# Edge stage of a two-layer graph network: one register load per word, one-hots built ahead, low parts of h on GpSimd

### What does this kernel compute?

```python
def _L0_gnn_ref(x, edge_index, W, b, diffusion_weights):      # x: 1024 x 512, 16384 edges
    h = x @ W + b
    row, col = (edge_index[0], edge_index[1])
    adj = jnp.zeros((N, N), dtype=h.dtype)
    adj = adj.at[row, col].set(1.0)
    adj = adj.at[col, row].set(1.0)
    adj = adj + jnp.eye(N, dtype=h.dtype)
    adj = adj / jnp.maximum(adj.sum(axis=1, keepdims=True), 1.0)
    out = diffusion_weights[0] * h
    cur = h
    for i in range(3):
        cur = adj @ cur
        out = out + diffusion_weights[i + 1] * cur
    return jax.nn.relu(out)

x = x + _L0_gnn_ref(_layernorm(x), edge_index, ...)
x = x + _L0_ffn_ref(_layernorm(x)[None], ...)[0]     # 64 experts, 6 per token
x = x + _L1_gnn_ref(_layernorm(x), ..., edge_index)  # sums over the same edges
x = x + _L1_ffn_ref(_layernorm(x)[None], ...)[0]     # 8 experts, 1 per token
```

### What was edited?

Five things change. TensorE loads one word of bank numbers for each 8 chunks, four chunks before its first use, in place of 8 words for each 64 chunks; the first word of a half is loaded ahead of the wait for the banks. The low parts of h are computed by GpSimd. The ring of source one-hots leaves xnT, which the products of h read, for free space in the tile that holds the weights; so heads and the first 8 chunks' one-hots are built between the evacuations of h, and ScalarE builds its first two there also. The preparation of the edges (transposes and block counts, now one compare and one reduction for 7 blocks) is placed before the products of h. Expert weights 0 and 1 are loaded after the edge stage.

```diff
+            for i in range(NT):
+                pool.wait_ge(h_hi, i + 1)
+                pool.tensor_tensor(cur0_lo[:, i, :], xn[:, i, :], cur0_hi[:, i, :].bitcast(F32), ALU.subtract).then_inc(h_lo, 1)
...
-            sp.wait_ge(h_done, NT)
+            sp.wait_ge(m_done, 2)
...
-            for b in range(1, NT):
-                link(v.tensor_scalar(pick, blk, float(b), None, ALU.is_lt))
-                link(v.tensor_reduce(small[:, 8 + b:9 + b], pick, X, ALU.add))
-            v.memset(zerob, 0.0).then_inc(pairf_ready, 1)
+            link(v.tensor_tensor(before_b, blk.unsqueeze(1).broadcast_to([P, NT - 1, P]),
+                                 iota[:, 1:NT].unsqueeze(2).broadcast_to([P, NT - 1, P]), ALU.is_lt))
+            v.tensor_reduce(small[:, 9:16], before_b.bitcast(F32), X, ALU.add).then_inc(pairf_ready, 1)
...
-            for i in range(4):
+            free_units = range(OHB - NT)
+            dst_onehots(0)
+            for i in range(2):
                 evacuate_h(i)
-            dst_onehots(0)
-            evacuate_h(4)
+            dst_onehots(1)
...
+            for i in range(2, 4):
+                evacuate_h(i)
+            heads(0)
+            for i in range(4, NT - 1):
+                evacuate_h(i)
+            chunks(0, 0, free_units)
+            evacuate_h(NT - 1)
             ve.wait_ge(h_evac, NT)
             ve.sem_inc(banks_free, 1)
+            chunks(0, 0, range(OHB - NT, OHB))
+            for lo, hi in ((1, 2), (2, 4), (4, EC // OHB)):
+                with ve.Fori(lo, hi) as g:
+                    chunks(0, g, range(OHB))
+                if lo < 4:
+                    dst_onehots(1 + lo)
...
             with pe.Fori(0, 2) as h:
+                word = word_of(0)
                 pe.wait_ge(banks_free, h * 2 + 1)
...
                 for c in range(EC):
-                    if c % GROUP == 0:
-                        _, group_words = nc.values_load_multi_w_load_instructions(
-                            words[0:1, c // RING:(c + GROUP) // RING], engines=[mybir.EngineType.PE], min_val=0, max_val=8 ** RING - 1)
+                    if c % RING == RING // 2 and c + RING < EC:
+                        next_word = word_of(c // RING + 1)
+                    if c % RING == 0 and c:
+                        word = next_word
...
-                    bank = (group_words[c % GROUP // RING] // 8 ** (c % RING)) % 8
+                    bank = (word // 8 ** (c % RING)) % 8
```

More of the change, by code:

```diff
@@ L22 @@
 EC = NE // P
-GROUP = 64
 OHB = 16
@@ L134, in build @@
         xnT_words = xnT[:].rearrange("p k n -> p (k n)")
-        ohs = xnT_words.bitcast(BF16).rearrange("p (b n) -> p b n", b=OHB)
+        ohs = ring[:].rearrange("p u n -> p (u n)")[:, KD * D:KD * D + OHB * 256].bitcast(BF16).rearrange("p (b n) -> p b n", b=OHB)
+        before_b = mT[:, 1, 0:(NT - 1) * P].rearrange("p (b n) -> p b n", n=P)
         ohx = zone[:, 19456:19968].bitcast(BF16).rearrange("p (b n) -> p b n", b=NT)
@@ L589, in _, with split_h @@
             evac_transposes(0)
-            sc.wait_ge(ld_bc, 64)
-            for i in range(NT + 1):
+            def split_h(i):
                 if i < NT:
@@ L598, in _ @@
                     nc.scalar.activation(xn[:, i - 1, :], xn[:, i - 1, :], ACT.Copy, scale=dwb[:, 0:1]).then_inc(h_term, 1)
-            sc.wait_ge(src_ready, 1)
             squares = [0]
@@ L608, in square @@
                 squares[0] += 1
-                return sq.bitcast(F32), squares[0]
+                return h, c, sq.bitcast(F32), squares[0]
             def onehot(h, c, sq, n):
@@ L618, in onehot @@
                 nc.scalar.activation(ohs[:, slot % OHB, :], sq, ACT.Relu, bias=1.0, scale=-2.0).then_inc(oh_act, 1)
+            sc.wait_ge(ld_bc, 64)
+            sc.wait_ge(src_ready, 1)
+            turns = [[c for c in range(EC) if c % OHB in ACT_TURNS[h]] for h in range(2)]
+            early = [c for c in turns[0] if NT + c <= OHB]
+            for i in range(2):
+                split_h(i)
+            first = [square(0, c) for c in early]
+            for sq in first:
+                onehot(*sq)
+            for i in range(2, NT + 1):
+                split_h(i)
             for h in range(2):
-                turns = [c for c in range(EC) if c % OHB in ACT_TURNS[h]]
-                ahead = square(h, turns[0])
-                for c, later in zip(turns, turns[1:] + [None]):
+                left = [c for c in turns[h] if h or c not in early]
+                ahead = square(h, left[0])
+                for later in left[1:] + [None]:
                     now = ahead
@@ L626, in _ @@
                         ahead = square(h, later)
-                    onehot(h, c, *now)
+                    onehot(*now)
                 sc.wait_ge(m_done, h + 1)
@@ L802, in _ @@
             edges_to_float()
-            v.tensor_scalar(diag, ident[:], blk[:, 0:1], None, ALU.mult)
-            for b in range(1, NT):
-                link(v.tensor_scalar(pick, blk, float(b), None, ALU.is_lt))
-                link(v.tensor_reduce(small[:, 8 + b:9 + b], pick, X, ALU.add))
-            v.memset(zerob, 0.0).then_inc(pairf_ready, 1)
+            v.memset(zerob, 0.0)
+            v.tensor_scalar(diag, ident[:], blk[:, 0:1], None, ALU.mult).then_inc(pairf_ready, 1)
+            link(v.tensor_tensor(before_b, blk.unsqueeze(1).broadcast_to([P, NT - 1, P]),
+                                 iota[:, 1:NT].unsqueeze(2).broadcast_to([P, NT - 1, P]), ALU.is_lt))
+            v.tensor_reduce(small[:, 9:16], before_b.bitcast(F32), X, ALU.add).then_inc(pairf_ready, 1)
             ve.wait_ge(cols_done, 1)
@@ L826, in evacuate_h @@
                 v.tensor_tensor(xn[:, i, :], ps[:, H_BANKS[i % 4], :], b0b[:], ALU.add).then_inc(h_evac, 1)
[L827 to L832, removed]
             v.tensor_scalar(edge_n, edge_f[:, 0, :], -1.0, None, ALU.mult).then_inc(src_ready, 1)
@@ L849, in dst_onehots, with onehot_src, heads, chunks @@
                                 dloc[:, c].unsqueeze(2).broadcast_to([P, DST_BATCH, P]), ALU.is_equal).then_inc(ohd_ready, 1)
-            for i in range(4):
+            def onehot_src(u, h, s_):
+                v.tensor_scalar(ohs[:, u, :], iota[:, h * 512:(h + 1) * 512], s_, None, ALU.is_equal).then_inc(oh_ready, 1)
+            def heads(h):
+                for b in range(1, NT):
+                    if h:
+                        ve.wait_ge(oh_used, OHS + HEAD)
+                    else:
+                        v.tensor_scalar(ohx[:, b, :], iota[:, 0:P], edge_x[:, 1, b:b + 1], None, ALU.is_equal)
+                    onehot_src(b, h, edge_x[:, 0, b:b + 1])
+            def chunks(h, g, units):
+                for u in units:
+                    if u % 4 == 0 and units is not free_units:
+                        ve.wait_ge(oh_used, g * OHB + (u + 4 + NT - OHB + HEAD + h * (OHS + HEAD)))
+                    if u not in ACT_TURNS[h]:
+                        onehot_src((NT + u) % OHB, h, edge_f[:, 0, bass.ds(g * OHB + u, 1)])
+            free_units = range(OHB - NT)
+            dst_onehots(0)
+            for i in range(2):
                 evacuate_h(i)
-            dst_onehots(0)
-            evacuate_h(4)
+            dst_onehots(1)
             ve.wait_ge(x_done, 1)
@@ L861, in _ @@
             link(v.scalar_tensor_tensor(x_dst, x_own, float(8 * N), x_dst, ALU.mult, ALU.add))
-            evacuate_h(5)
-            dst_onehots(1)
-            for i in range(6, NT):
+            for i in range(2, 4):
                 evacuate_h(i)
+            heads(0)
[3 more added lines that the diff above has]
+            evacuate_h(NT - 1)
             ve.wait_ge(h_evac, NT)
             ve.sem_inc(banks_free, 1)
-            split_h(NT - 1)
-            def onehot_src(u, h, s_):
-                v.tensor_scalar(ohs[:, u, :], iota[:, h * 512:(h + 1) * 512], s_, None, ALU.is_equal).then_inc(oh_ready, 1)
-            for h in range(2):
[L876 to L892, removed]
+            chunks(0, 0, range(OHB - NT, OHB))
[4 more added lines that the diff above has]
+                    dst_onehots(1 + lo)
+            for h in range(2):
+                if h:
+                    heads(1)
+                    with ve.Fori(0, EC // OHB) as g:
+                        chunks(1, g, range(OHB))
                 ve.wait_ge(m_done, h + 1)
@@ L1202, in _ @@
                 transpose_rows(0, i)
+            pe.wait_ge(pairf_ready, 1)
+            for t in range(2):
+                t_.transpose(ps[:, 5, t * P:(t + 1) * P], pair_f[:, t, :], ident[:])
+            mm(ps[:, 6, 0:P], onesf, diag, True, True)
+            pe.wait_ge(pairf_ready, 2)
+            mm(ps[:, 6, P:P + NT - 1], onesf, small[:, 9:16], True, True).then_inc(cols_done, 1)
             pe.wait_ge(ld_w0, 16)
@@ L1211, in _ @@
                 last.then_inc(h_done, 1)
[L1212 to L1219, removed]
+                if i == 2:
                     pe.wait_ge(on_ready, 1)
@@ L1232, in _, with word_of @@
             pe.wait_ge(words_ready, 1)
```

(3 more changed lines are left out.)

### What does the profiler show before the change?

How to read it: one execution, slowest core, us unless ns; L and a number is a source line. 1 busy time by engine, 2 the same in 40 slices (tenths; PEclk the granted TensorE clock), 3 DMA queues, 4 the chain that set the end, 5 groups by cost and what they waited for, 6 DMA issues and landing times.

```text
span 1074.4 us, 16414 instructions
## 1 busy us (share of the span) xinstructions
PE 937.0 (87%) x4692; PEld 615.7 (57%) x4693; DVE 426.9 (40%) x951; ACT 203.5 (19%) x393; POOL 205.7 (19%) x267
## 2 busy tenths in 40 slices
PE   4977789999999989899999899899963889999991
PEld 2422258778644465576776677577641336847870
DVE  5877652556593212221122211221214884422112
ACT  2377652001200001111111111111110111110110
POOL 1000000000037601111112211211217870020003
PEclk9988886999899989899999999999995999999996
DMA  8999940011414447897779998998875550056975
GB/s 324 396 385 386 386 167 1 1 36 43 157 73 190 176 128 264 317 379 272 256 248 337 380 343 273 367 351 300 310 268 155 166 152 1 1 196 243 366 272 176
DMA packets 74322, 248.20 MB, mean 231 GB/s; under 512 B 13071, under 2 KB 13711, under 8 KB 64416
## 3 DMA queue, kind: packets, MB, share of 16 engines
q1 hardware_dynamic: 53584, 200.08, 51.2%
q0 software_dynamic: 18816, 44.05, 12.2%
q10 hardware_dynamic: 1872, 3.41, 0.8%
HBM read 164.94 MB, written 83.36 MB: 231 GB/s over the span
## 4 chain that ended last, share of the span: by engine, by line
PE 76%; DVE 9%; DMA 7%; issue 6%; POOL 1%; ACT 1%; DVEq 0%; POOLq 0%; SPq 0%; ACTq 0%
PE ps L1184 62%; PE ps L1230 5%; PE ps L1362 4%; DMA ring<-in_we 2%; DVE xres L1099 2%; PE ps L1266 2%; DMA zone<-sorted_in 2%; DVE xnT L873 2%; PE ps L1364 1%; PE ps L1195 1%; DMA zone<-slot_out,gki 1%; DMA xres<-in_x 1%; DVE zone L1015 1%; POOL zone L553 1%; DVE stats L767 1%
## 5 line engine op out<-in xcount | busy, mean ns | idle before, releaser
L1184 PE MATMUL ps<-zone 128*128 128x128 f32 (+4 forms) x1200 | 221.3, 373 | 26.8 <-DVE zone L793 14.7
L1184 PEld LDWEIGHTS ps<-zone 128*128 128x128 f32 (+1 forms) x1200 | 147.8, 178 | 85.9 <-issue 73.4
L517 POOL DMA_DIRECT2D slot_out<-xnT x128 | 73.7, 576 | 356.4 <-ACT xnT L576 349.2
L1026 DVE TENSOR_TENSOR zone<-zone,ps 128x256 f32<-128x256 f32 (+1 forms) x49 | 23.0, 470 | 220.4 <-ACT zone L664 220.4
L1184 PE MATMUL ps<-ring,zone 128*64 128x256 f32 (+1 forms) x568 | 105.5, 437 | 4.9 <-DVE zone L1015 3.2
L510 POOL DMA_INDIRECT slot_in<-xn,dki x48 | 47.7, 995 | 320.2 <-issue 320.2
L1184 PE MATMUL ps<-zone,ring 128*128 128x128 f32 (+1 forms) x704 | 101.1, 304 | 2.6 <-DMA ring<-in_we 1.4
L1184 PEld LDWEIGHTS ps<-zone,ring 128*128 128x128 f32 x704 | 97.7, 197 | 6.5 <-issue 6.1
L1015 DVE COPY zone<-ps 128x512 f32<-128x512 f32 (+1 forms) x77 | 58.0, 753 | 87.7 <-PE ps L1362 48.8
L576 ACT ACTIVATE xnT<-ps 128x512 f32<-128x512 f32 (+1 forms) x109 | 59.2, 543 | 176.9 <-PE ps L1184 118.5
L1230 PE MATMUL ps<-xnT,zone 128*128 128x512 bf16 x270 | 73.9, 430 | 20.1 <-issue 11.8
(11 more groups left out here) (228 smaller groups left out, 955.0 us busy)
## 6 DMA issues: line engine op xcount, KB each, us to landing
ring<-in_we SPq DMA_DIRECT2D x39, 1536.0 KB, 8.9
zone<-in_we SPq DMA_DIRECT2D x32, 1536.0 KB, 9.6
slot_in<-zone SPq DMA_DIRECT2D x1, 24576.0 KB, 67.9
slot_out<-zone SPq DMA_DIRECT2D x1, 16384.0 KB, 110.5
zone<-slot_in SPq DMA_DIRECT2D x36, 256.0 KB, 7.5
spare<-in_we SPq DMA_DIRECT2D x6, 1536.0 KB, 7.8
slot_out<-xnT POOLq DMA_DIRECT2D x54, 128.0 KB, 7.3
zone<-slot_in SPq DMA_DIRECT2D x46, 128.0 KB, 7.5
```

The lines of the kernel that those rows point to most:

```text
L517: pool.dma_start(rows_, src).then_inc(o_stored[u], 16)
L1026: v.tensor_tensor(act[:, u, :, 0:n], sil[:, u, :].rearrange("p (f n) -> p f n", f=KF)[:, :, 0:n], ps[:, 2 * u + 1, 0:KF * CAP].rearrange(" ...
L1184: return t_.matmul(o, l, r, start=start, stop=stop)
```

### What were the times without the change?

| | |
|---|---|
| median of 3 runs | 1071.31 us (1069.7 to 1073.41) |
| profiled execution, its span | 1076.35 us, 1074.4 us |
| TensorE, VectorE, ScalarE, GpSimd busy | 937.0, 426.9, 203.5, 205.7 us |
| first matmul of h | 21.74 us |
| TensorE edge stage (L1230 to L1257) | starts 51.64 us, ends 148.97 us |
| edge products, L1230 | x270, 73.9 us busy, 20.1 us idle before |
| source one-hots on VectorE, L873 | x214, 350 ns each |
| low parts of h on VectorE, L832 | x8, 685 ns each |
| mean granted TensorE clock, 60 to 75 and 75 to 90 us | 0.85, 0.73 |

### What happened to the run time?

Change in run time: +1.3%.

The changed kernel takes 1087.55 us (median of 5 runs, 1079.69 to 1092.09) where the kernel before took 1073.41 us (median of 5, 1069.7 to 1083.52): a ratio of 1.0129, interval 1.008 to 1.0178.

A forecast was written before the change was run, and what follows sets the result against it. TensorE was taken to bound the edge stage, its products back to back except for word loads or a late VectorE. Gains of 4 us in each half, about 8 us reaching the kernel's end, gave 1063 us, range 1053 to 1072.

The forecast's parts named there:

- the price of a single load: Edge stage, TensorE's queue: 15 single loads in each half at up to 0.45 us, about 6 and 6.8 us.
- Hiding behind running products: First half of the edge stage: part of the loads' 6 us hides behind running products or VectorE's stalls; no size given.
- The rival: One load holds TensorE's queue 1 us or more; 30 cost over 30 us, kernel near 1077 us; slower by over 0.3%: 0.12.
- slow tails: Edge stage, after load gaps: some eight products at half pace cost 1.6 us more; fewer such tails with single loads.
- The start of the stage: First half: heads and eight one-hots ready, word 0 loaded, so chunk 0 starts near 55 us, not 60.73: 5.5 us gained.
- The second half: Edge stage: loads and two slow tails, near 10.5 us, give way to 15 loads, 6.8 us: 4 us gained.
- Moving the subtractions: Start of the first half: taking the subtractions off VectorE moves nothing, since the products of h still set it.

The follow-up runs named there:

- no checks: Changed kernel with the two range checks behind each word load left out; 1083.0 us, 1.0059 of the kernel before.
- late zeroing: Changed kernel with the zeroing of expert outputs and sorted rows issued only after the edge stage; 1100.6 us (one execution).
- groups without checks: Changed kernel with 8 words loaded at once per 64 chunks, without the 16 range checks behind each load; 1065.38 us (one execution).

### Why was the prediction wrong?

The kernel is 1.3% slower because TensorE's queue stops for each of the 30 single word loads inside the two halves: 35.05 us of pauses, where the kernel before had gaps of 18.50 us. The stage's last product ended 12.06 us later. With the words loaded in groups again and all else of the change kept, the pauses are 18.56 us, the stage ends 15.0 us sooner, and the kernel takes 1074.12 us, level with the kernel before (ratio 1.0001, 0.9965 to 1.0036). With the single loads put alone into the kernel before, it takes 1088.44 us, as slow as with the whole change.

- **The step that failed was the price of a single load, "at up to 0.45 us".** It was got by dividing a pause of about 4 us by its 8 words. That took the price to go by the word. But a part of it, about 1 us, goes by the load, and each single load pays it again; the rest goes by the word, above all the range checks (two instructions behind each word compare the register with its bounds). Without checks, and while DMA transfers run, a load of one word paused TensorE for about 1.1 us and one of eight words for about 1.5 us (mean of 0.93 and 2.04); a check took 0.14 us, from eight-word loads with and without their checks. One checked load of one word is then 1.1 + 2 x 0.14 = 1.4 us, as the trace shows beside transfers (1.3 to 1.5 us). Of a checked eight-word load, some 2.2 us of 3.7 are its 16 checks. The thirty loads cost 35.05 us, less than 30 x 1.4 because the last seven ran at about 0.7 us after the transfers had ended; 13.5 us were counted.
- **Hiding behind running products** was granted as a small relief. There is none to see: the pause stands at the load, four chunks ahead of the first use, and beside transfers stays at 1.1 us when nothing reads the register until then. Whether the load holds the queue or the next register instruction waits for it is open.
- **The rival, that one load alone holds TensorE's queue for 1 us or more, was what happened.** It was given a small chance and 1077 us. Its "over 30 us" of loads was right (35.05 us). Against them it set the 5.5 us gained at the start as well as all four gaps and their slow tails (products at half pace after a gap), some 21 us; but most of those 5.5 us are the first gap, 4.24 us, which it so counted twice.
- **The start of the stage went as forecast.** The heads (the seven extra products) and early one-hots were ready: the first head ran at 52.56 us, and chunk 0 near 54.2 us (52.56 plus 7 of 11 equal parts of 2.54 us) against a forecast of 55 and 60.73 before. The 15 loads behind it, 20.38 us, took it all back: the first half's products ended at 107.34 us, 4.8 us later than before (102.55), where 4 us less was forecast. The second half, from its first instruction to its last product, grew from 43.8 to 51.1 us where 4 us less was forecast.
- **Moving the subtractions** (the low parts of h, from VectorE to GpSimd) was forecast to gain nothing at the start, and no gain or loss from it is seen; no run undid it alone. GpSimd took 1,798 ns for each low part where VectorE took 685. ScalarE waited 6.2 us for them, but TensorE's own wait for them is behind the edge stage, more than 100 us later.
- **The slow tails all but vanished**, and are worth less than assumed: the 270 products took 70.0 us in place of 73.9, 3.9 us less for four tails that were counted at 1.6 us each. The granted clock was 1.00 (2.4 GHz) in nearly all of the stage, but 0.83 from 110 to 120 us.

### What carries over to other kernels?

A pause divided by the number of things in it is no price of one of them: before a batch is split, look at which instructions it is made of and which of them will be repeated. In this kernel a register load in TensorE's queue was not hidden by placing it four chunks ahead of its use. Load many words at once (eight cost about 1.5 us, one 1.1), and leave out range checks on values that are safe by construction (0.14 us each); loading them all outside of the stretch that sets the time is a further step that was not tried. Where two engines of a ring are shown to wait for each other for nearly the same time, look in the queue of either for an instruction that the busy time does not count.

### What did the runs show of the hardware?

DMA traffic lengthens a word load by about 0.7 us. Beside transfers at 385 to 388 GB/s a checked load of one word mostly paused TensorE for 1.3 to 1.4 us; with the transfers stopped, 0.7 us, in the same half of the same run. Without its checks a load paused TensorE for about 1.1 us beside transfers and about 0.4 us after they had ended, so the checks' 0.3 us did not change. The Trainium skill, Runtime: NRT & Kernel Launch, section Instruction fetch mechanics, puts a register load at about 200 ns per register even in bulk, speaking of loads from HBM. These loads from SBUF agree only in bulk: eight words took about 1.5 us, 0.19 us each, but one word took 0.4 to 1.1 us.

The adjacency stage behind the edge stage has two lengths. It took 21.78 us before (151.84 to 173.62) and 20.7 to 22.3 us in the traces of the five other variants (groups again, single loads alone, no checks, late zeroing, groups without checks), but 12.59 us in the trace of the changed kernel (163.90 to 176.49). TensorE's clock differs; first the kernel before, then the changed kernel, each in its own table by stretch (columns as above):

```profile
160.00:165.00 5.00, 5.00 (x21) 4.61 (x21) 0.58 (x2) 2.11 (x5) 0.00 (x0) 0.50 0.00 0
```

```profile
165.00:170.00 5.00, 5.00 (x40) 4.71 (x39) 0.88 (x3) 3.81 (x7) 0.00 (x0) 1.00 1.01 430
```

At 0.50 (1.2 GHz) 21 matmuls go in 5 us, at 1.00 (2.4 GHz) 40. That gave back 9.2 us of the 12.06 that the edge stage had lost, in that execution. The other four executions of the changed kernel took 1086.08 to 1092.09 us, at mean granted clocks of 0.947 to 0.950 against 0.957, so they probably had no such gift; they left no trace of the stage. The single loads alone don't bring it: three variants that kept them show the long stage. What decides the clock there stays open.
